# The first local-attention stack of an eight-core block chain: six layers as twelve blocks of code, or as one block of 80 units with the MLP inside it

## Time and profile before

| what | value |
| --- | --- |
| median of 3 timed runs | 4878.23 us (4710.45 to 4894.18) |
| profiled execution, its own time | 4746.89 us |
| its span, slowest core | 4745.0 us |
| the stage, from its first transfer to its last addition | 2298.1 to 4078.7 us |
| PE busy in the whole span | 3591.9 us (76%) |
| DVE, ACT, POOL busy | 3002.9, 2170.8, 2270.0 us |

### The profile page before, as it was taken

The page is one execution under the profiler, slowest core; times in us unless marked ns, Lnnn a source line. Parts: engine busy times, 40 slices in busy tenths (PEclk is TensorE's granted clock), DMA queues, the critical chain, the costliest instruction groups (busy, mean ns, idle before and its releaser), DMA issues. The chain is left out here.

```text
span 4745.0 us, 81895 instructions; the slowest of 8 cores (4676.8 to 4745.0 us)
## 1 busy us (share of the span) xinstructions
PE 3591.9 (76%) x29828; PEld 2081.6 (44%) x29828; DVE 3002.9 (63%) x4670; ACT 2170.8 (46%) x4338; POOL 2270.0 (48%) x2071
## 2 busy tenths in 40 slices
PE   6577778776787559857688788787877878786977
PEld 2122224231222236523366476464655656354555
DVE  5999971458996664455575674664747575366643
ACT  3544442135554126610365565564655555311655
POOL 0599950006992117504375474562737465024633
PEclk7588897786777669967799899897998989876877
DMA  1122210002220000030132122121322212100000
GB/s 42 37 71 71 71 44 15 9 3 69 98 101 24 0 20 1 10 125 27 55 96 93 50 87 83 57 89 56 102 76 79 91 55 78 37 0 24 1 20 3
DMA packets 107023, 245.72 MB, mean 52 GB/s; under 512 B 20071, under 2 KB 36655, under 8 KB 104450
## 3 DMA queue, kind: packets, MB, share of 16 engines
q1 hardware_dynamic: 105666, 237.35, 15.5%
q0 software_dynamic: 960, 3.15, 0.2%
HBM read 189.58 MB, written 50.86 MB: 51 GB/s over the span
## 5 line engine op out<-in xcount | busy, mean ns | idle before, releaser
L3084 POOL TENSOR_TENSOR L_ffn_l_t<-L_ffn_l_t 128x512 f32<-128x512 f32 x328 | 418.9, 1277 | 470.3 <-DVE L_ffn_l_t L3125 468.0
L485 PE MATMUL L_attn_Y<-L_attn_hC,ident 128*128 128x512 f32 x768 | 506.6, 764 | 39.0 <-POOL L_attn_hC L563 32.8
L3123 DVE TENSOR_TENSOR L_ffn_l_t<-L_ffn_l_A,w_L_ffn_tabs 128x512 f32<-128x512 f32 x328 | 225.4, 687 | 212.9 <-ACT L_ffn_l_sq L2989 212.3
L505 ACT ACTIVATE L_attn_dA<-L_attn_dt,L_attn_A 128x512 f32<-128x512 f32 x384 | 256.9, 688 | 224.6 <-DVE L_attn_h L644 220.9
L3095 POOL TENSOR_TENSOR L_ffn_l_t<-L_ffn_l_t,L_ffn_l_rn 128x512 f32<-128x512 f32 x328 | 345.6, 1054 | 24.3
L2989 ACT ACTIVATE L_ffn_l_sq<-L_ffn_l_A 128x512 f32<-128x512 f32 x328 | 195.7, 597 | 347.5 <-PE L_ffn_l_A L2879 338.7
L2879 PE MATMUL L_ffn_l_A<-L_ffn_w_high,L_ffn_h_high 128*128 128x512 f32 x496 | 258.9, 522 | 124.8 <-DVE L_ffn_h_low L3160 67.0
L556 POOL TENSOR_TENSOR L_attn_dBx<-L_attn_dtx,L_attn_Bs 128x512 f32<-128x512 f32 x256 | 319.3, 1280 | 6.2 <-DVE L_attn_h L644 6.0
L474 PE MATMUL L_attn_Cb<-L_attn_parts,L_attn_pick 64*128 64x512 f32 x256 | 152.4, 595 | 177.8 <-DVE L_attn_hC L654 131.4
L2900 PE MATMUL L_ffn_l_T<-ident,L_ffn_l_t 128*128 128x128 f32 x1312 | 219.1, 295 | 54.6 <-POOL L_ffn_l_t L3095 54.6
L474 PEld LDWEIGHTS L_attn_Cb<-L_attn_parts,L_attn_pick 64*128 64x128 f32 x256 | 55.6, 217 | 443.9 <-DVE L_attn_hC L654 369.7
(11 more groups left out here) (437 smaller groups left out, 9285.7 us busy)
## 6 DMA issues: line engine op xcount, KB each, us to landing
L_ffn_l_vs<-L_ffn_vd SPq DMA_DIRECT2D x552, 128.0 KB
L_attn_Bs<-L_attn_Brows SPq DMA_DIRECT2D x128, 512.0 KB, 3.7
L_ffn_vd<-L_ffn_l_vn SPq DMA_DIRECT2D x64, 512.0 KB, 2.6
w_L_ffn_wqkv<-in_L_ffn_wqkv SPq DMA_DIRECT2D x6, 1536.0 KB, 6.3
w_L_ffn_wo<-in_L_ffn_wo SPq DMA_DIRECT2D x6, 512.0 KB, 6.9
w_L_ffn_tabs<-in_L_ffn_tabs SPq DMA_DIRECT2D x6, 512.0 KB, 7.9
w_L_ffn_w<-in_L_ffn_w SPq DMA_DIRECT2D x8, 384.0 KB, 3.0
L_ffn_vd<-L_ffn_l_vn SPq DMA_DIRECT2D x8, 384.0 KB, 3.0
```

Source lines behind the costliest of these rows:

```text
L485: nc.tensor.matmul(Y[o][:, half(s)], chip.ident[:, :], hC[:, k % HC, :], start=state(s) == 0, stop=state(s) == NS - 1).then_inc(Y_ps, 1)
L505: nc.scalar.activation(dA[k % DA][:, :], dt[:, o, span(s)], ACT.Exp, scale=A[:, o, state(s):state(s) + 1]).then_inc(dA_in, 1)
L3084: nc.gpsimd.tensor_tensor(here, here, t2[:, g % 2, :, :, :], ALU.add).then_inc(sum_in, 1)
L3123: nc.vector.tensor_tensor(t1[:, g % GRING, :, :, :], x, table(0), ALU.mult).then_inc(t1_in, 1)
```

```diff
-def grouped_attention(chip, tag, t, heads, window, n_q, sems, first_mask, loads):
+def local_pipeline(chip, tag, depth, heads, window, n_last):
...
+    LAG, AHEAD, VRING, GRING, NORMS, QUARTERS = 4, 2, 2, 5, 3, 4
+    B1, B2 = 2, 2 + 2 * HB
+
+
+    n_out = [n_last + (depth - 1 - l) * (window + 2) for l in range(depth)]
+    cuts = [groups_of(n + 1, window) for n in n_out]
+    k_first = [k[0][0] for _, k in cuts]
+    steps = [(l, b) for l in range(depth) for b in range(BATCH)]
+    units = [(s, u) for s, (l, _) in enumerate(steps) for u in range(len(cuts[l][0]))]
+    NU, NS = len(units), len(steps)
+    first_unit = [units.index((s, 0)) for s in range(NS)] + [NU]
+    layer_start = [first_unit[l * BATCH] for l in range(depth)] + [NU]
+    layer_of = lambda s: steps[s][0]
...
+    MLP_PLACES = (0, 1, 3, 4, 5, 6)
+    mlp_at = {}
+    for s in range(NS):
+        for m, p in enumerate(MLP_PLACES):
+            mlp_at.setdefault((first_unit[s + 1] + 2 + p // 2, p % 2), []).append((m, s))
+    mlp_order = sorted(mlp_at)
+    mlp_before = lambda place: max((p for p in mlp_order if p < place), default=None)
+    layout_at = {first_unit[s + 1] + 2: s for s in range(NS)}
+    fill_at = {first_unit[s] - 3: s for s in range(1, NS)}
...
+            through_A += [("o", n - 2)] * (k == 1 and 2 <= n < NU + 2)
+            through_T += [("o", n - 1, i) for i in range(2) if k == 2 and 1 <= n <= NU]
...
+    splits_at = {}
+    for l in range(1, depth):
+        at = layer_start[l] - 3
+        splits_at.setdefault((at, 2), []).extend((l, c) for c in range(PARTS))
+        splits_at.setdefault((at, 3), []).extend((l, c) for c in range(PARTS, 2 * PARTS))
+        splits_at.setdefault((at + 1, 3), []).extend((l, c) for c in range(2 * PARTS, CHUNKS))
+    scale_at = {layer_start[l] - 4: l for l in range(1, depth)}
...
+        pT, o, oT = tile("pT", [P, PAIRS, P]), tile("o", [P, PAIRS, 2, HD]), tile("oT", [P, PAIRS, P])
+        hs, xc, xsq, xn = [tile(n, [P, n_out[0]]) for n in ("hs", "xc", "xsq", "xn")]
+        rstd = xsq
+        ge, hid = [tile(n, [P, HB, n_out[0]]) for n in ("ge", "hid")]
...
+                if n == layer_start[l] + 5:
+                    sp.wait_ge(w_low_in, CHUNKS * (l + 1))
+                    if l + 1 < depth:
+                        need(sp, wo_ps, layer_start[l])
+                        need(sp, t2_in, last_group[layer_start[l] - 1] if l else 0)
+                        need(sp, tab_in, l)
+                        load_layer(l + 1)
+                    else:
+                        sp.wait_ge(saved, 16)
+                        sp.dma_start(x0_back, x0[:, :, :]).then_inc(back_in, 16)
+                if l and n == layer_start[l] + 6:
+                    sp.wait_ge(up_ps, 3 * BATCH * l)
+                    sp.dma_start(w1[:, :, :], dram["w1"][l]).then_inc(w1_in, 16)
+                if l and n == layer_start[l] + 7:
+                    sp.wait_ge(down_ps, BATCH * l)
+                    sp.dma_start(w2[:, :, :], dram["w2"][l]).then_inc(w2_in, 16)
...
+            def product(out, s, start, c):
+                pe.wait_ge(h_low_in, s + 1)
+                pe.wait_ge(w_low_in, split_count(layer_of(s), c))
...
+            def mlp_consumed(place):
+                for m, s in mlp_at[place] if place else []:
+                    if m == 0:
+                        pe.wait_ge(centred, s + 1)
+                    if m == 1:
+                        pe.wait_ge(logged, s + 1)
+                    if m == 2:
+                        pe.wait_ge(g_in, HB * s + 2)
+                    if m == 3:
+                        pe.wait_ge(g_in, HB * s + 3)
+                        pe.wait_ge(hid_in, HB * s + 1)
+                    if m == 4:
+                        pe.wait_ge(hid_in, HB * s + 3)
+                    if m == 5:
+                        pe.wait_ge(out_in, s + 1)
...
+                mlp_consumed(mlp_before((n, 0)))
...
+            def mlp(n, half):
+                if (n, half) not in mlp_at:
+                    return
+                need(pe, less_in, 2 * min(n + 1, NU))
+                mlp_consumed(mlp_before((n, half)))
+                for m, s in mlp_at[n, half]:
+                    if m == 0:
+                        pe.wait_ge(moved_a, s + 1)
+                        pe.wait_ge(moved_d, s + 1)
+                        nc.tensor.matmul(S[1][:, 0:width(s)], chip.mean_mat[:, :], hs[:, 0:width(s)], start=True, stop=True).then_inc(mean_ps, 1)
+                    if m == 1:
+                        pe.wait_ge(squared, s + 1)
+                        nc.tensor.matmul(S[1][:, 0:width(s)], chip.mean_mat[:, :], xsq[:, 0:width(s)], start=True, stop=True).then_inc(var_ps, 1)
+                    if m == 2:
+                        pe.wait_ge(normed, s + 1)
+                        pe.wait_ge(w1_in, 16 * (layer_of(s) + 1))
+                        up(0, s, 0, 1)
+                        up(1, s, 1, 1).then_inc(up_ps, 1)
+                    if m == 3:
+                        up(0, s, 2, 1)
+                        up(1, s, 0, 0).then_inc(up_ps, 1)
+                    if m == 4:
+                        up(0, s, 1, 0)
+                        up(1, s, 2, 0).then_inc(up_ps, 1)
+                    if m == 5:
+                        pe.wait_ge(hid_in, HB * (s + 1))
+                        pe.wait_ge(w2_in, 16 * (layer_of(s) + 1))
+                        for j in range(HB):
+                            mm = nc.tensor.matmul(S[0][:, 0:width(s)], w2[:, j, :], hid[:, j, 0:width(s)], start=j == 0, stop=j == HB - 1)
+                        mm.then_inc(down_ps, 1)
...
+                        mlp(n, k - 1)
                     if k == 1 and 1 <= n <= NU:
                         mix(n - 1)
-                    if k == 2 and n >= 2:
+                    if k == 1 and 2 <= n < NU + 2:
                         project_out(n - 2)
-                if 1 <= n <= NU:
-                    turn_outputs(n - 1)
+                    if k == 2 and 1 <= n <= NU:
...
+            def split(l, c):
+                act.wait_ge(wqkv_in, 16 * (l + 1))
+                if l:
+                    act.wait_ge(v_ps if c >= 2 * PARTS else proj_ps, last_use[l - 1, c])
+                nc.scalar.activation(w_high[:, columns(c)], wqkv[:, columns(c)], ACT.Copy).then_inc(w_high_in, 1)
+
+            def lay_out(s):
+                need(act, centred, s)
+                act.wait_ge(x_in, first_unit[s + 1])
+                nc.scalar.activation(hs[0:D // 2, 0:width(s)], chip.xw[0:D // 2, steps[s][1], here(s)], ACT.Copy).then_inc(moved_a, 1)
+
+            def gate(s, j, bank):
+                act.wait_ge(up_ps, 3 * s + (2 if j == 2 else 1))
+                need(act, hid_in, HB * (s - 1) + j + 1)
+                nc.scalar.activation(ge[:, j, 0:width(s)], S[bank][:, 0:width(s)], ACT.Gelu,
+                                     bias=vec[:, layer_of(s), B1 + HB + j:B1 + HB + j + 1]).then_inc(g_in, 1)
+
+            def mlp(n, half):
+                for m, s in mlp_at.get((n, half), []):
+                    w = slice(0, width(s))
+                    if m == 0:
+                        act.wait_ge(centred, s + 1)
+                        need(act, scaled, s)
+                        nc.scalar.activation(xsq[:, w], xc[:, w], ACT.Square).then_inc(squared, 1)
+                    if m == 1:
+                        act.wait_ge(var_ps, s + 1)
+                        nc.scalar.activation(rstd[:, w], S[1][:, w], ACT.Ln, bias=chip.eps[:, 0:1]).then_inc(logged, 1)
+                        act.wait_ge(logged, s + 1)
+                        nc.scalar.activation(rstd[:, w], rstd[:, w], ACT.Exp, scale=-0.5).then_inc(rstd_in, 1)
+                    if m == 2:
+                        gate(s, 0, 0)
+                        gate(s, 1, 1)
+                        nc.scalar.preload_act_table_set(LN_EXP)
+                    if m == 3:
+                        gate(s, 2, 0)
+                        nc.scalar.preload_act_table_set(LN_EXP)
...
+                        now, v = xn[:, 0:width(s)], vec[:, layer_of(s), :]
+                        pool.wait_ge(rstd_in, s + 1)
+                        need(pool, up_ps, 3 * s)
+                        nc.gpsimd.tensor_tensor(now, xc[:, 0:width(s)], rstd[:, 0:width(s)], ALU.mult).then_inc(scaled, 1)
+                        pool.wait_ge(scaled, s + 1)
+                        nc.gpsimd.tensor_scalar(now, now, v[:, 0:1], v[:, 1:2], ALU.mult, ALU.add).then_inc(normed, 1)
...
+            def hidden(s, j, bank):
+                dve.wait_ge(up_ps, 3 * s + (2 if j == 0 else 3))
+                dve.wait_ge(g_in, HB * s + j + 1)
+                need(dve, down_ps, s)
+                nc.vector.scalar_tensor_tensor(hid[:, j, 0:width(s)], S[bank][:, 0:width(s)], vec[:, layer_of(s), B1 + j:B1 + j + 1],
+                                               ge[:, j, 0:width(s)], ALU.add, ALU.mult).then_inc(hid_in, 1)
+
+            def mlp(n, half):
+                for m, s in mlp_at.get((n, half), []):
```

(169 more changed lines are left out.)

260 lines of the change are left out of this document (135 added, 125 removed).

## The result

The changed kernel took 4573.98 us (median of 4 runs, 4558.12 to 4661.51), the kernel before 4797.92 us (4710.45 to 4894.18). Their ratio is 0.9663, 95% interval 0.9606 to 0.972: faster by 3.4%. The profiled execution took 4576.04 us against 4746.89 us.

What follows compares the result with a forecast made beforehand. PE sets the pace in the full attention pipeline. Terms 1340, 130, 90 and 30 give about 1590 us against 1781, gain 190; waits take 40, leaving 150, from 4747 to about 4600. Predicted 4610 us, range 4490 to 4770.

Steps and rivals of the forecast that it cites:

- the gain is idle time between layers: Between layers of the stage: five drains and refills with their barriers go away; stage gain 190 us, 150 expected after waits.
- none of PE's work goes away, so that only idle time is gained: On PE in this stage: all its work stays, so the gain is only idle time.
- attention, ends and weight splits need 1460 us (1340 + 90 + 30): Stage sum without MLP work in ticks: 80 units about 1340 us, loading, filling and tail 90, splits before five layers 30.
- a third of the MLP's PE work disappears in the ticks, which leaves 130 us: In the ticks: about 202 us of MLP PE work meets 176 us of idle in pieces; 130 us added.
- the waits give back 40 us: In each engine's fixed queue: the new order of waits, six dependent steps, takes some 40 us off the gain.
- The way to the other side: On PE's path: 123 us of ACT table loads plus 1.5 us per step cost 339 us; about 4895 us, slower chance 0.05.
- The 1.5 us for each step: On PE's path: 1.5 us for each of the 144 MLP steps, part of the 339 us cost.
- hiding the MLP in the ticks is itself a gain: In the attention ticks: the MLP's matmuls run inside, using 176 us of PE idle, so about a third of them disappears.

## Why the prediction was right, and where two of its terms were off

The main cause of the measured gain is that the stage no longer drains and refills between its six layers. With the stage cut into six blocks again, the MLP still in the ticks, the kernel took 4732 to 4739 us where the changed one took 4536 to 4546 us and the kernel before 4687 to 4726 us; the stage went from 1622 to 1813 us, 38 us for each of the five drains, where it had been 1775 us before the change. That cut also put the split of a layer's weights at the start of its block; its share of the 38 us was not tried, and the first product came 5.0 us after the first instruction of a block.

**That the gain is idle time between layers: right in the main.** The forecast was a gain of 150 us, with 1630 us for the stage; that is 4597 us, and 4610 us was put down. Measured were 4573.98 us and 1622 us, a gain of 153 us in the stage.

**That none of PE's work goes away, so that only idle time is gained: right by count, not by time.** The same 23712 matmuls kept PE busy for 1391.9 us before, 1346.6 us after (1356.0 us when the changed kernel was run again) and 1409.4 us with the drains put back, at a mean granted clock of 0.91, 0.94 (0.93) and 0.89. So 36 to 45 of the 153 us gained, and 53 to 63 of the 191 us that the drains cost, are PE's own work taking less or more time. That was in no term of the sum.

**That attention, ends and weight splits need 1460 us (1340 + 90 + 30): 37 us too much.** With every MLP left out the stage took 1401 us. The 90 us had the last MLP in them, which runs with no attention beside it and took 22 us in the changed kernel; with it, 1423 us. A unit took 17.2 us with splits and layer changes in it, so 80 of them are 1378 us, and about 45 us are left for the start and the end.

**That a third of the MLP's PE work disappears in the ticks, which leaves 130 us, and that the waits give back 40 us: 170 us where about 199 us were measured (221 us with the last MLP).** Before the change the MLP's six blocks took some 270 us. Its two parts were off by more than their sum, in opposite directions. With 144 hidden products done twice, 109 us of PE work cost 43 us, or 0.4 us for each; at that rate the 173 us that PE is busy with the MLP (1346.6 less 1174.0) are about 70 us, not 130, an estimate that carries the rate of one group over to all. What is not PE work is then about 150 us, against the 40 us given to the waits (or about 130 us without the last MLP). The table loads are the largest known part of it: without them the stage was 63 us shorter, although ScalarE was busy for only 1070 of 1622 us. The other 90 us or so were not taken apart: the last MLP at the end, the score banks that the MLP shares with the attention, and the added DVE and ACT work were not tried one by one.

The two sums, 37 us too much and 29 us too little, nearly cancel, and inside the second PE's part was too large and the waits' part too small. The total was right by more than its terms deserved; that part of it is luck.

**The way to the other side, table loads ahead of the exponentials and 1.5 us for each MLP step, 339 us: a real mechanism at less than half its price.** The loads cost 63 of their 123 us, and all that the MLP costs beyond its PE work is about 150 us by the estimate above. The 1.5 us for each step were not tested. PE's transposes of q and k waited 71.4 us for ScalarE to empty the bank of the turned outputs, and 15.0 us without the loads; but with the old order inside the tick this wait was 1.3 us at the same total time, so it is where the loss showed in this order, and the path of the loads stays open beyond that. The Trainium skill, in "ScalarE: Activation LUTs", section "What ACT_TABLE_LOAD costs", gives about 1283 ns for the load and a drain of about 1380 ns for each switch. This case's rows agree on the load, 1.28 us, and not on the drain: the next instruction starts within 0.02 us of the load's end, and here the rows decide.

**That hiding the MLP in the ticks is itself a gain** was half of the argument, and it does not stand alone. With the MLP in the ticks and the drains kept, the stage took 1813 us, 38 us more than before the change. The MLP has to be in the ticks so that the pipeline can run on; it is the running on that pays. The new order inside the tick, tried by going back to the old one, made no difference (0.9682 of the kernel before, against 0.9663).

## What to carry to other kernels

Before stages are merged, price the boundary, not the work: the drain, the refill, and the lower clock that the refill runs at, here 38 us for each boundary of layers. Work moved into a full pipeline is not free at the share that the busiest engine is idle: here 221 us remained of 270, and short instructions of an engine with plenty of room (table loads, 63 of 123 us) counted for half their time. The largest wait on PE does not tell what to mend: one of 71.4 us went away with the old order of the tick, another of 92.8 us came, and the time stayed. When a sum comes out right, leave one part out in a run, to see whether its terms were right too.

## What the runs showed of the hardware that was not expected

- The granted clock follows the drains. In 80 us around the end of a layer it was 0.94 and 0.97 in the merged pipeline (PE busy 67.0 and 64.7 us), and 0.76 and 0.76 with the drains put back (52.2 and 53.8 us). At the first of these drains PE had stood idle for 9.91 us, and the clock was 0.50 in the next 13.76 us, the slower of its two levels (1.2 and 2.4 GHz), then 0.99. Most 128x512 products took 0.63 us each there, against 0.39 to 0.40 us in the running pipeline.
- Two table loads can stand back to back with nothing between: 1.28 us at 3902.26 and again at 3903.55 us, the first of them for nothing, since the next gate loads Gelu's table again. This is the end of the stage; in a full tick other instructions stand between (at 2606.98 us a copy starts 0.01 us after such a load of 1.28 us ends).
